# Row maxima of the first pair of heads moved into the projection of q, k and v, and first operands of two stages loaded a stage earlier

### What does this kernel compute?

```python
# first layer, 16 heads of 64
att = exp((inputs @ attention_weights - max) * temperature)
cumv = cumsum(einsum('bsi,ihk->bshk', inputs, values), axis=1)
attn_out = att[..., None] * cumv / (att * counts + 1e-30)[..., None]
op = attn_out.reshape(B, S, 1024) @ operator + vector[:, None, :]
res = relu(concat([inputs, op]) @ ff1 + ff1_bias) @ ff2 + ff2_bias + inputs
x = layernorm(res) * ln_gamma + ln_beta
# second layer, 16 heads of 32
mod = silu(c) @ w_ada + b_ada                      # shifts, scales, gates
h = ln(x) * (1 + sc_msa) + sh_msa
q, k, v = split(h @ w_qkv + b_qkv, 3)              # rope on the first 32 columns of q and k
scores = q @ k.T / sqrt(32) + rel_table[bucket]    # 2048 x 2048 for each of 2 x 16 heads
ctx = softmax(scores) @ v
x = x + g_msa * (ctx @ w_out + b_out)
x = x + g_mlp * (gelu(h2 @ w_mlp1 + b_mlp1) @ w_mlp2 + b_mlp2)
```

### Which lines change?

prepare also loads the first chunk of x, splits it and forms its running sum. In the last chunk of first_layer w_qkv is loaded and split in thirds, and the first chunk of the projection is transposed, modulated and split. project_qkv makes the rows of steps in its fifth chunk, loads q, k and the bias of the first pair of heads there (their rows come from chunks 0 to 3), and hosts the pair's 128 units in its last three chunks: one unit behind each group of three matmuls, 48, 48 and 32 of them. In these chunks VectorE takes the maxima in fixed places between the rotations and the roundings of q and k. The attention starts with scores at once; the units of the second pair are dealt into steps 16 to 55 of the first pair, and those of the last eight steps stay as before.

```diff
+def load_pair(sp, g, n, q, k, wide, done):
+
+    b, r = n // PB, (n % PB) * (2 * HD)
+    rows = lambda src: src[bass.ds(b, 1), bass.ds(r, 2 * HD), :].rearrange("o (a r) s -> r (o a) s", a=2)
+    parts = ((q, 0, g["q_hi"]), (k, 0, g["k_hi"]), (q, 1, g["q_hi"]), (k, 1, g["k_lo"]), (q, 2, g["q_lo"]), (k, 2, g["k_hi"]))
+    for dst, i, src in parts:
+        sp.dma_start(f32(dst[HD * i:HD * i + HD, :, :]), rows(src)).then_inc(done, 16)
+    h = (n % PB) * 2
+    sp.dma_start(f32(k[AUG:P, :, :]), g["key_rows"][bass.ds(h, 2), :, :].rearrange("a r s -> r a s")).then_inc(done, 16)
+    for a in range(2):
+        sp.dma_start(wide[a][:, PAD:PAD + BAND], g["band"][h + a]).then_inc(done, 16)
+
+
+def send_maxima(sp, q, m_hi, m_lo, n, m_hi_done, m_lo_done, m_in):
+
+    for i, (src, done) in enumerate(((m_hi, m_hi_done), (m_lo, m_lo_done))):
+        sp.wait_ge(done, n + START)
+        row = f32(q[MROW + i:MROW + i + 1, :, :]).rearrange("o a (t i r) -> o i (a t) r", i=P // SQ, r=SQ)
+        for j in range(P // SQ):
+            sp.dma_start(row[:, j], f32(src[SQ * j:SQ * j + SQ, :])).then_inc(m_in, 16)
+
...
+            (four(g["x_chunks"][0]), w["x_hi"], w["x_lo"]),
...
+            dve.wait_ge(lo_pool, NP - NV + START)
+            dve.wait_ge(scan_begun, 2 + START)
+            for k in range(KD):
+                dve.tensor_tensor_scan(xt[:, k, :], w["ones"][:, :].to_broadcast([P, CH]), xt[:, k, :], w["carry"][:, k, :],
+                                       ALU.mult, ALU.add).then_inc(scan_done, 1)
...
+            def load_third(i):
+                sp.dma_start(xt, g["w_qkv"][:, i * D:(i + 1) * D].rearrange("(k p) n -> p k n", p=P)
+                             ).then_inc(wq_in, 16)
...
-                    sp.wait_ge(c_lo_done, n + 1 + START)
+                sp.wait_ge(c_lo_done, n + 1 + START)
+                if last:
+                    load_third(0)
+                else:
...
                     sp.wait_ge(attn_done, n * MB + (m - 3) + START)
                     load_ratio(n, m)
+                if last:
+                    sp.wait_ge(wq_lo_done, 2 + START)
+                    load_third(1)
+                    sp.wait_ge(attn_done, NT * MB + START)
+                    sp.dma_start(xn0[:, :, :], g["xn_tiles"][0].rearrange("(t p) d -> p t d", p=P)).then_inc(xn0_in, 16)
+                    sp.wait_ge(wq_lo_done, 4 + START)
+                    load_third(2)
...
-            def chunk(n):
-                pe.wait_ge(x_lo_done, n + 1 + START)
+            def transposes(k):
+                pe.wait_ge(h_done, max(k - 1, 0) + START)
+                for t in range(TT):
+                    mm = pe.transpose(ring[:, k % 2, t * P:(t + 1) * P], xn0[:, t, k * P:(k + 1) * P], g["ident_sb"][:, :])
+                mm.then_inc(tr_mm, 1)
...
+                if last:
+                    pe.wait_ge(xn0_in, 16 + START)
+                    transposes(0)
+                    transposes(1)
...
+            def upper_third(i):
+                act.wait_ge(wq_in, 16 * (i + 1) + START)
+                if i < 2:
+                    act.wait_ge(x_used, NT + START)
+                else:
+                    act.wait_ge(cumv_mm, NT * MB + START)
+                act.activation(over_hi[i], xt, ACT.Copy).then_inc(wq_hi_done, 1)
+
+            def modulate(k):
+                act.wait_ge(tr_mm, k + 1 + START)
+                act.wait_ge(h_lo_done, max(k - 1, 0) + START)
+                act.activation(h[:, k % 2, :], ring[:, k % 2, :], ACT.Identity, bias=g["mod_cols"][:, 1, k, 0:1],
+                               scale=g["mod_cols"][:, 0, k, 0:1]).then_inc(h_done, 1)
...
+                if last:
+                    modulate(0)
+                    modulate(1)
+                    upper_third(2)
+                    modulate(2)
+                    modulate(3)
                 root(n, 0)
...
+            def lower_third(i, j):
+                pool.wait_ge(wq_hi_done, i + 1 + START)
+                pool.tensor_tensor(half(over_lo[i], j), half(xt, j), half(f32(over_hi[i]), j),
+                                   ALU.subtract).then_inc(wq_lo_done, 1)
+
+            def lower_h(k):
+                pool.wait_ge(h_hi_done, k + 1 + START)
+                pool.tensor_tensor(h_lo[:, 0, k, :], h[:, k % 2, :], f32(h_hi[:, 0, k, :]),
+                                   ALU.subtract).then_inc(h_lo_done, 1)
...
+                    if last and m in (6, 7):
+                        lower_third(1, m - 6)
+                if last:
+                    lower_h(0)
+                    lower_h(1)
+                    lower_third(2, 0)
+                    lower_third(2, 1)
+                    lower_h(2)
+                    lower_h(3)
+                else:
+                    split_x(n + 1)
+                    split_c(n + 1)
                 for t in range(TT):
                     pool.wait_ge(norm_done, n * TT + (t + 1) + START)
                     pool.tensor_tensor(z[:, t, :], z[:, t, :], rows[:, 0, :], ALU.mult).then_inc(gamma_done, 1)
 
+            split_c(0)
...
+        LOOPED = NCH
+        HOSTS = {}
+        e = 0
+        for n in range(LOOPED + 1, NT):
+            for i in range(NQK + TT):
+                HOSTS[n, i] = list(range(e, min(e + KD, UNITS)))
+                e = min(e + KD, UNITS)
+        assert e == UNITS
+        hosted = lambda n, i: HOSTS.get((n, i), []) if isinstance(n, int) else []
+        last_unit = lambda n, i: UNITS - 1 in hosted(n, i)
 
...
+            def load_first_pair():
+                for i in range(4):
+                    sp.wait_ge(krow_done, i + 1 + START)
+                    sp.dma_start(g["key_rows"][4 * i:4 * i + 4].rearrange("h r s -> (h r) s"), f32(krow(i))).then_inc(krow_out, 16)
+                for out in qk_out:
+                    sp.wait_ge(out, 32 * 2 * LOOPED + START)
+                sp.wait_ge(krow_out, 64 + START)
+                sp.wait_ge(pads_done, 3 + START)
+                sp.dma_start(steps[AUG:MROW, :], g["here"]).then_inc(here_in, 16)
+                load_pair(sp, g, 0, q0, k0, wide0, pair_in)
...
+            def unit(n, i, k):
+                for e in hosted(n, i)[k:k + 1]:
+                    a, qt, kc = unit_tile(e)
+                    if e == 0:
+                        pe.wait_ge(here_done, 2 + START)
+                        pe.wait_ge(pair_in, 16 * LOADS + START)
+                    pe.wait_ge(unit_max, max(e - 1, 0) + START)
+                    pe.matmul(top[:, e % 2, :], q0[0:MROW, a, qt * P:(qt + 1) * P], k0[0:MROW, a, kc * CH:(kc + 1) * CH],
+                              start=True, stop=True).then_inc(unit_mm, 1)
 
...
                     for k in range(KD):
                         mm = matmul3(pe, ring[:, i % 2, :], w_hi[:, k, j * P:(j + 1) * P], w_lo[:, k, j * P:(j + 1) * P],
                                      h_hi[:, s, k, :], h_lo[:, s, k, :], k == 0, k == KD - 1)
-                    mm.then_inc(qk_mm, 1)
+                        if k == KD - 1:
+                            mm.then_inc(qk_mm, 1)
+                        unit(n, i, k)
                     if i in (2, 3):
                         pe.wait_ge(qk_done, n * NQK + (i - 1) + START)
-                        pe.wait_ge(rope_sin, n * 2 + (i - 2) + START)
-                        pe.matmul(pr, rot[:, :], qk[0:HD, i - 2, :], start=True, stop=True).then_inc(rot_mm, 1)
...
+            def unit(e):
+                a, qt, kc = unit_tile(e)
+                out, at = mx[:, QB * a + qt, kc:kc + 1], unit_band(qt, kc)
+                if at is not None:
+                    dve.wait_ge(unit_max, max(e - 1, 0) + START)
+                    dve.wait_ge(unit_mm, e + 1 + START)
+                    dve.sem_inc(held, 1)
+                    dve.tensor_tensor_reduce(out=trash[:, e % 2, :], in0=top[:, e % 2, :], in1=wide0[a][:, at:at + CH],
+                                             scale=1.0, scalar=-3.0e38, op0=ALU.add, op1=ALU.max,
+                                             accum_out=out).then_inc(unit_max, 1)
+                else:
+                    dve.wait_ge(unit_mm, e + 1 + START)
+                    dve.tensor_reduce(out, top[:, e % 2, :], AX.X, ALU.max).then_inc(unit_max, 1)
+
+            def maxima():
+                dve.wait_ge(unit_max, UNITS + START)
+                dve.tensor_reduce(nm, mx, AX.X, ALU.max, negate=True).then_inc(nm_done, 1)
+                dve.wait_ge(nm_done, 1 + START)
+                dve.sem_inc(held, 1)
+                dve.transpose(nt[:, :], nm).then_inc(nt_done, 1)
 
...
+            def here_rows():
+                dve.wait_ge(here_in, 16 + START)
+                dve.wait_ge(krow_out, 64 + START)
+                for a in range(2):
+                    dve.tensor_copy(q0[AUG:MROW, a, :], steps[AUG:MROW, :]).then_inc(here_done, 1)
+
+            casts = {2: (0,), 3: (1, 2), 4: (3,), 5: (4,), 6: (5,), 7: (6, 7)}
+
+            def hosting_chunk(n, s, last):
+                for i in range(NQK):
+                    for e in hosted(n, i):
```

(154 more changed lines are left out.)

492 lines of the change are left out of this document (272 added, 220 removed).

### What did one profiled run look like?

The page is one execution under the profiler, slowest core; times in us unless marked ns, Lnnn a source line. Parts: engine busy times, 40 slices in busy tenths (PEclk is TensorE's granted clock), DMA queues, the critical chain, the costliest instruction groups (busy, mean ns, idle before and its releaser), DMA issues. The chain is left out here.

```text
span 3868.0 us, 51244 instructions
## 1 busy us (share of the span) xinstructions
PE 3576.6 (92%) x17212; PEld 2235.9 (58%) x17212; DVE 2281.9 (59%) x4614; ACT 1462.8 (38%) x2602; POOL 2300.6 (59%) x1177
## 2 busy tenths in 40 slices
PE   6799999499699999999999999999995869999998
PEld 3677777377544444444444444444432658888787
DVE  3254645343498888888888888888841522222222
ACT  2111111122106666666666666666663021111111
POOL 1344443343208888888888988888896423333333
PEclk8899999799859999999999999999997989999999
DMA  6423131444631332122333212233003820000000
GB/s 243 139 92 103 65 127 46 152 167 171 203 74 39 67 69 63 32 54 64 69 67 70 56 34 59 64 69 67 18 13 110 311 95 33 33 33 33 33 33 33
DMA packets 188947, 319.52 MB, mean 83 GB/s; under 512 B 64371, under 2 KB 80915, under 8 KB 178839
## 3 DMA queue, kind: packets, MB, share of 16 engines
q1 hardware_dynamic: 180501, 310.88, 27.7%
q10 hardware_dynamic: 8256, 6.29, 0.7%
HBM read 219.18 MB, written 103.69 MB: 83 GB/s over the span
## 5 line engine op out<-in xcount | busy, mean ns | idle before, releaser
L1426 POOL TENSOR_TENSOR probs<-probs 128x1024 f32<-128x1024 f32 x640 | 1509.5, 2400 | 217.8 <-ACT probs L1305 216.1
L1305 ACT ACTIVATE probs<-ps 128x512 f32<-128x512 f32 x2048 | 1085.8, 602 | 660.9 <-DVE ps L1358 310.7
L1342 DVE TENSOR_REDUCE mx<-ps 128x1 f32<-128x512 f32 x1344 | 867.2, 684 | 127.0 <-PE ps L1200 124.5
L1200 PE MATMUL ps<-k,q 126*128 126x512 f32 x2048 | 818.0, 433 | 49.1 <-DMA v<-v_d 32.9
L1205 PE MATMUL ps<-q,k 128*128 128x512 f32 x2048 | 802.3, 426 | 2.7 <-DMA q<-m_lo 2.7
L1205 PEld LDWEIGHTS ps<-q,k 128*128 128x128 f32 x2048 | 370.0, 189 | 510.3 <-DVE mx L1342 172.7
L1215 PE MATMUL ps<-probs,v 128*32 128x512 f32 x4096 | 546.3, 605 | 3.8 <-ACT cx L1279 2.7
L1200 PEld LDWEIGHTS ps<-k,q 126*128 126x128 f32 x2048 | 398.2, 196 | 239.1 <-ACT probs L1305 94.9
L1337 DVE CUSTOM_DVE_ANT_0 trash<-ps,wide 128x512 f32<-128x512 f32 x704 | 470.4, 684 | 42.7 <-PE ps L1200 33.1
L1881 POOL TENSOR_TENSOR u_lo<-u,u_hi 128x512 fp32r<-128x512 f32 x128 | 175.8, 1375 | 447.8 <-DVE u_hi L1831 447.8
L1358 DVE TENSOR_TENSOR ps<-ps,wt 128x256 f32<-128x256 f32 (+2 forms) x704 | 277.7, 439 | 178.5 <-PE ps L1205 176.9
(11 more groups left out here) (211 smaller groups left out, 4722.2 us busy)
## 6 DMA issues: line engine op xcount, KB each, us to landing
rb<-ratio_d SPq DMA_DIRECT2D x128, 128.0 KB, 5.2
q<-q_hi_d SPq DMA_DIRECT2D x32, 512.0 KB, 9.1
k<-k_hi_d SPq DMA_DIRECT2D x32, 512.0 KB, 11.7
x<-x_d SPq DMA_DIRECT2D x16, 1024.0 KB, 5.3
xk<-in_x_t SPq DMA_DIRECT2D x8, 1024.0 KB, 11.4
xt<-in_x_chunks SPq DMA_DIRECT2D x8, 1024.0 KB, 7.7
y<-in_x_tiles SPq DMA_DIRECT2D x8, 1024.0 KB, 5.4
x_d<-z SPq DMA_DIRECT2D x8, 1024.0 KB, 4.3
```

The costliest lines, as they stand in the source:

```text
L1200: pe.matmul(out, q[0:MROW, u, a, qt * P:(qt + 1) * P], k[0:MROW, u, a, kc * CH:(kc + 1) * CH], start=True, stop=True).then_inc(unit_mm, 1)
L1305: act.activation(pe_ring[:, t % RING, a, :], bank(n, u, at["score", t, a]), ACT.Exp).then_inc(exp_done, 1)
L1342: dve.tensor_reduce(out, scores, AX.X, ALU.max).then_inc(unit_max, 1)
L1426: pool.tensor_tensor(out, other, last, ALU.add).then_inc(added, 1)
```

### How long did it take before?

| | |
|---|---|
| median of 3 runs | 3870.21 us (3868.04 to 3873.69) |
| profiled execution | 3869.77 us, span 3868.0 us |
| granted TensorE clock, mean | 0.957 |
| TensorE busy | 3576.6 us (92%) |
| VectorE busy | 2281.9 us (59%) |
| ScalarE busy | 1462.8 us (38%) |
| GpSimd busy | 2300.6 us (59%) |

### Faster or slower?

Change in run time: -1.1%.

The kernel after takes 3829.66 us (median of 4 runs, 3828.89 to 3831.2) beside 3871.95 us for the kernel before on the same chip: ratio 0.9892, 95% interval 0.9875 to 0.991. It is 42 us faster; 83 us were forecast.

What follows compares the result with a forecast made beforehand. TensorE was taken to bound the kernel where the change acts, with VectorE setting the pace in the attention's opening. Terms: -16 - 25 - 106 + 29 + 12 + 8 + 15 = -83 us, so 3787 us, between 3763 and 3825.

Steps and rivals of the forecast that it cites:

- Fetching the first pair: Projection's fifth chunk (chunk 4 counted from 0): step rows and loads of the first pair, +8 us.
- The first layer's earlier start: First layer: x prepared one stage earlier, so matmuls start near 102 us instead of 119.31 us, -16 us.
- The start of the projection: Projection: weights and first chunk ready, matmuls start near 698 instead of 728.4 us; -25 us after 5 us extra work.
- The hosted units: Projection chunks: 128 units at about 0.23 us of TensorE each, +29 us, and two-bank ring stalls, +12 us.
- The strongest case against: Projection chunks: each hosted unit makes TensorE wait 1.1 us for VectorE's queue; about 3885 us, slower at chance 0.05.
- the two starts: Earlier first matmuls in the first layer, -16 us, and in the projection, -25 us.
- The opening: Attention's opening: 122 us of waiting and units, of which about 16 us of barrier and setup stay, -106 us.
- The first pair: Attention's first pair: units in 40 of 64 steps instead of spread over all, +15 us.

### Why was the prediction wrong: the direction held, the price of fetching the first pair did not?

The change makes the kernel 42 us faster (3871.95 to 3829.66 us), where 83 us were forecast and a range of 3763 to 3825 us was given. The main cause of the gain is that the first pair's 128 units (one matmul of 128 x 512 scores and its row maxima each) no longer stand alone between two stages: from the projection's last matmul to the attention's first score 118.8 us became 19.0. Of these 100 us some 47 come back in the three projection chunks that now host the units, and 12 in the first pair, so that 40 are left. With the units put into a block behind the projection, and all else as changed, the kernel took 3884.93 us, 55 us more and above the kernel before; about half of the 55 us is that this block ran slower than the old opening. The second part, 31 us, is that the projection's first matmul starts at 697.83 instead of 728.44 us, where it waited for the weights to be split; they are now split in the last chunk of the first layer (this is read from the timelines, and no run took this part away by itself). The largest part of the missing 40 us is the traffic of the first pair in one chunk of the projection.

- **Fetching the first pair was priced at 8 us, and took some 27.** This is the step that failed. The prediction saw the step rows (extra rows of the operands that GpSimd makes) and the loads, but not how much has to pass the DMA engines in a chunk of 38 us: stores of the step rows (4 x 1 MB), loads of the pair (6 x 512 KB of q and k, 512 KB of step rows and twice 192 KB of bias), beside the chunk's own stores. The engines were full (busy share 1.00 and 1.03 in two stretches of 10 us). The queue issued nothing from 860.8 us until the step rows had landed at 872.6 us, and the chunk's own stores stood behind them and the loads; VectorE waited 24.8 us for a store before it could reuse its slot, and TensorE stood still for 21.8 us. With the lower clock behind the stall the chunk took 62.8 us instead of 38.4, and the first unit waited another 2.55 us for rows of q that VectorE copies. With the six loads of q and k left out TensorE's wait was 5.6 us and the kernel took 3811.88 us, inside the range. With the step rows made and stored at the projection's start it was 8.9 us, but the first chunk lost most of that again (3825.62 us). With the loads behind the stores of four of the chunk's tiles the kernel took 3818.01 us: the fifth chunk was back at 38.3 us, and the wait moved to the stores of v and the first unit (15.2 us). So the order of the queue is worth some 12 of the 27 us, and some 15 stay when it is turned, with the engines still full (busy share 1.02 and 1.01). The Trainium skill, "DMA: Bandwidth & Descriptors", section "Issuing engines are not separate DMA queues", says that DMAs started by the scalar, sync or gpsimd engine all run on the same 16 DMA engines and interleave, whichever of them started them; by that, another queue for the loads would not have made room on the engines, though it could have changed the order. The trace agrees as far as it goes, with its full engines; another queue was not tried, nor were loads spread over several chunks.
- **The first layer's earlier start was priced at 16 us, and was worth 3.** Its first matmul did move from 119.31 to 104.18 us. But ScalarE issues four copies that skew the bias at the start of that layer, and these issues held it until 133.3 us; its first rounding, which the layer's second product waits for, moved from 136.49 to 133.42 us only. Before, the issues ended at 128.8 us, ahead of the work, and so no wait was put down to them. With the copies issued in the layer's last chunk the first rounding came at 122.06 us and the kernel took 3820.54 us. Of the 3 us nothing was left at the layer's end, where the new transposes and splits stand (last root at 685.38, before 684.98 us).
- **The start of the projection** was forecast at 25 us, 5 us of extra work already taken off. From the layer's last root to the projection's first matmul 43.5 us became 12.5, which is 31, and the extra work in the layer took some 3.5.
- **The hosted units** were forecast at 29 us of TensorE and 12 us of stalls, 41 in all, and cost 47: the three chunks grew from 112 to 162 us, 2.55 us of which is the first unit's wait counted above. With VectorE's maxima left out they took 147.4 us, so TensorE's own share is 32 us and VectorE's 15. This step held. The strongest case against, that every unit makes TensorE wait 1.1 us for VectorE, did not occur; its time of 3885 us does not come out of its own terms either (128 x 1.1 us in place of the 41, with no gain at the two starts, gives some 3928 us).
- **The opening** was forecast at -106 and gave -100: from the last matmul of the projection to the first score it was 118.8 us before, not 122, and 19.0 us are left, not 16.
- **The first pair**, with the second pair's units in 40 of its 64 steps, was forecast to take 15 us longer; it took 12.

In sum, the errors are 19 us for the fetch of the first pair, 10 for the two starts together, 6 for the hosted units and 6 for the opening, less 3 for the first pair: 38 of the 41 us.

### What carries over to other kernels?

Work moved forward into a full stage brings its operands along: add up the bytes that have to pass in the stretch where they are first available, at the rate that a trace shows for such transfers, beside what the stage moves itself, and not only the engines' time. Look also at what stands behind them in the same queue: here the order alone was worth 12 us. When a stage is to start earlier, look at every engine's first instructions there, DMA issues too: what ended just ahead of the old start can become the new limit, and no wait before shows it. Where two engines hand tiles over and have no other work, look at the number of banks between them: 128 units cost some 100 us in a block with two banks, and 47 us between the matmuls of another stage with the same two.

### What did the runs show of the hardware that was not expected?

- With the DMA engines full, the stretch of the step rows' stores (860 to 870 us) went at 416 GB/s, and that of the pair's loads (880 to 890 us) at 208 GB/s: the same busy share moved half the bytes.
- The issues of four skewed copies held ScalarE's queue from 103.81 to 133.3 us, in the kernel before from 100.68 to 128.8 us.
- TensorE came back at the lower clock level (about 0.8 us for a first matmul, then 0.63, against 0.39), after a stall of 5.6 us as it did after one of 21.8 us.
- A unit took 0.57 us in a kernel with six banks and about 0.78 us in one with two, both at the clock's lower level and with nothing else on TensorE and VectorE; that the banks make the difference was not tested by itself.
